# First masks made from spread lengths, weight groups sent whole, load waits moved to layer 1

## The diff under test

The masks of the first four tiles are made straight in M2 by DVE: lengths of these tiles are loaded as 8 rows, two matmuls spread them over the partitions, a product and a reduction pick each partition's own. All masks are stored in one go for the later tiles, and two of their four parts are made inside the tile loop. SP's queue sends weight groups whole, six token tiles ahead of the loop, and a group's biases right behind its weights. PE waits for a tile's tokens, weights and biases ahead of its layer 1, where it waited ahead of the score of the tile before. The large constants are issued ahead of the small ones, and the split of the second bias is done in four operations.

```diff
+M_DIRECT = 2 * TM
+        def loads_of_masks(group):
+
+            return group // RM + (group % RM >= M_DIRECT // TM)
...
+            sp.dma_start(lens8[:], lens.rearrange("(n u i) m -> n u i m", n=NC, i=NI)[0, :, 0, 0:M_DIRECT * NG]
+                         ).then_inc(lens_in, 16)
...
             load_biases(0, 1)
+            load_x(3)
+            for half in range(2):
+                spread_weights(1, half)
+            for part in range(2):
+                load_biases(1, part)
+            for t in range(4, RX):
+                load_x(t)
             sp.wait_ge(mask_ready, 1)
             for c in range(2):
-                sp.dma_start(mask_dram[c].rearrange("n t m -> t n m")[0:8],
-                             Mc[c:16:2].rearrange("p a g b m -> p (a g) (b m)")).then_inc(mask_stored, 16)
-            spread_weights(1, 0)
-            sp.wait_ge(mask_stored, 32)
-            for group in range(2):
-                load_masks(group)
-            for t in range(3, 5):
-                load_x(t)
-            spread_weights(1, 1)
-            for part in range(2):
-                load_biases(1, part)
-            for c in range(2):
-                sp.dma_start(mask_dram[c].rearrange("n t m -> t n m")[8:],
-                             Mc[16 + c:P:2].rearrange("p a g b m -> p (a g) (b m)")).then_inc(mask_stored, 16)
+                sp.dma_start(mask_dram[c].rearrange("n t m -> t n m"),
+                             Mc[c:P:2].rearrange("p a g b m -> p (a g) (b m)")).then_inc(mask_stored, 16)
             for s in range(NT):
                 if s % TM == 0 and 2 * TM <= s + TM < NT:
                     if s + TM >= RM * TM:
                         sp.wait_ge(sc_done, s + 2 * TM - RM * TM)
-                    if s + TM == 8:
-                        sp.wait_ge(mask_stored, 64)
+                    if s + TM == M_DIRECT:
+                        sp.wait_ge(mask_stored, 32)
                     load_masks(s // TM + 1)
-                if 5 <= s + 3 < NT:
-                    if s + 3 >= RX:
-                        sp.wait_ge(ttr_done, s + 4 - RX)
+                if RX <= s + 3 < NT:
+                    sp.wait_ge(ttr_done, s + 4 - RX)
                     load_x(s + 3)
-                group, half = s // TW + 1, s % TW
-                if 2 <= group and group * TW < NT and half < 2:
-                    if half == 0:
-                        sp.wait_ge(x2_done, s)
-                    spread_weights(group, half)
-                    load_biases(group, half)
+                group = s // TW + 1
+                if s % TW == 0 and 2 <= group and group * TW < NT:
+                    sp.wait_ge(x2_done, s)
+                    for half in range(2):
+                        spread_weights(group, half)
+                    for half in range(2):
+                        load_biases(group, half)
...
+            act.dma_start(big[:], cbig).then_inc(big_in, 16)
             act.dma_start(k8[:],
                           params[0:8, K_W8:K_W8 + 3].unsqueeze(0).to_broadcast([16, 8, 3])).then_inc(k8_in, 16)
-            act.dma_start(big[:], cbig).then_inc(big_in, 16)
...
+            def first_mask(t):
+                for b in range(2):
+                    for r in range(2):
+                        last = nc.vector.tensor_scalar(
+                            M2[:, t // TM, t % TM, (2 * b + r) * L:(2 * b + r) * L + L], iota[:],
+                            lens_at[:, b, t, r:r + 1], None, ALU.is_lt)
+                last.then_inc(first_masks, 1)
...
+            dve.wait_ge(lens_spread, 1)
+            for b in range(2):
+                ins = nc.vector.tensor_tensor(
+                    lens_sel[:, b], x1[:, 0, b * M_DIRECT * NG:(b + 1) * M_DIRECT * NG].rearrange("p (n g) -> p n g", g=4),
+                    big[:, C_M8:C_M8 + 64:16].unsqueeze(1).to_broadcast([P, 2 * M_DIRECT, 4]), ALU.mult)
+                ins.then_inc(lens_taken, 1)
...
-            masks(1, 4).then_inc(mask_ready, 1)
+            for t in range(2):
+                first_mask(t)
...
+            for t in range(2, M_DIRECT):
+                first_mask(t)
+            masks(1, 2)
...
+                if s == 1:
+                    masks(2, 3)
+                if s == 2:
+                    masks(3, 4).then_inc(mask_ready, 1)
...
-                pool.wait_ge(m_in[t // TM % RM], 16 * (t // TM // RM + 1))
+                if t < M_DIRECT:
+                    pool.wait_ge(first_masks, t + 1)
+                else:
+                    pool.wait_ge(m_in[t // TM % RM], 16 * loads_of_masks(t // TM))
...
+            pe.wait_ge(rows_ready, 1)
+            pe.wait_ge(lensf_ready, 2)
+            for b in range(2):
+                last = mm(x1[:, 0, b * M_DIRECT * NG:(b + 1) * M_DIRECT * NG], of_rows[:, b], lens8f[:], **whole)
+            last.then_inc(lens_spread, 1)
...
                     first_wait(turn)
+                    wait_for_loads(s, turn)
                     if s < TW:
-                        wait_for_loads(s)
                         pe.wait_ge(first_w, s + 1)
...
                     layer1_wide(s, 1)
-                    if TW <= s + 1 < NT:
-                        wait_for_loads(s + 1, turn)
```

More of the change, by code:

```diff
@@ L131, in build @@
         lensf = sb("lensf", [P, 4, NG])
+        lens8 = sb("lens8", [NU, M_DIRECT * NG], I32)
+        lens8f = sb("lens8f", [NU, M_DIRECT * NG])
+        of_rows = sb("of_rows", [NU, 2, P])
+        lens_sel = sb("lens_sel", [P, 2, 2 * M_DIRECT, 4])
+        lens_at = sb("lens_at", [P, 2, M_DIRECT, 2])
         iota = sb("iota", [P, L], BF16)
@@ L139, in build @@
         TS4 = sb("TS4", [AH1, 4, P])
-        cadd = sb("cadd", [P, AH2])
+        cadd = sb("cadd", [P, 4 * AH2])
         BDc = sb("BDc", [P, NG * AJ])
@@ L206, in build @@
         cb_first, cb_second, lensf_ready = sem("cb_first"), sem("cb_second"), sem("lensf_ready")
+        rows_ready, lens_spread, lens_taken, first_masks = (
+            sem(n) for n in ("rows_ready", "lens_spread", "lens_taken", "first_masks"))
         dve_chain = sem("dve_chain")
@@ L467, in _ @@
             ins.then_inc(bdc1_ready, 1)
+            ab = big[0:NU, C_E16:C_E16 + NU].rearrange("p (a b c) -> p b c a", a=2, b=2)
+            for b in range(2):
+                ins = nc.vector.tensor_copy(of_rows[:, b].rearrange("p (c a m) -> p c a m", c=2, a=2),
+                                            ab[:, b].unsqueeze(3).to_broadcast([NU, 2, 2, 32]))
+            ins.then_inc(rows_ready, 1)
+            def first_mask(t):
[5 more added lines that the diff above has]
+                last.then_inc(first_masks, 1)
             def masks(lo, hi):
@@ L494, in _ @@
                                         .to_broadcast([P, 2, 4, AH2])))
-            dve.wait_ge(lensf_ready, 1)
+            dve.wait_ge(lensf_ready, 2)
             masks(0, 1)
@@ L506, in _ @@
             dve.wait_ge(small_done, 1)
-            nc.vector.tensor_copy(cadd[:], x1[:, 1, 3 * AH2:4 * AH2])
+            nc.vector.tensor_copy(cadd[:].rearrange("p (g k) -> p g k", k=AH2),
+                                  x1[:, 1, 3 * AH2:4 * AH2].unsqueeze(1).to_broadcast([P, 4, AH2]))
             chain(nc.vector.tensor_copy(Dall[:, :, AH1:AJ], x1[:, 1, 0:3 * AH2].rearrange("p (m k) -> p m k", m=3)))
@@ L519, in _ @@
                 ins = nc.vector.tensor_tensor(
-                    Cf2[:, b].rearrange("p a r (g k) -> p (a r g) k", k=AH2),
-                    x2[:, b, 0:P].rearrange("p (n k) -> p n k", k=AH2),
-                    cadd[:].unsqueeze(1).to_broadcast([P, 16, AH2]), ALU.add)
+                    Cf2[:, b].rearrange("p r a m -> p a r m"), x2[:, b, 0:P].rearrange("p (a r m) -> p a r m", a=2, r=2),
+                    cadd[:].unsqueeze(1).unsqueeze(1).to_broadcast([P, 2, 2, 32]), ALU.add)
                 ins.then_inc(c2_evac, 1)
             dve.wait_ge(c2_evac, 2)
[L526 to L541, removed]
+            rest = Cf2[:].rearrange("p b r a m -> p (b r) (a m)")
+            of_c2 = [C3b[:].rearrange("p b r n m -> p (b r) n m")[:, :, part] for part in range(PARTS)]
+            chain(nc.vector.tensor_copy(of_c2[0], rest))
+            chain(nc.vector.tensor_tensor(rest, rest, of_c2[0], ALU.subtract))
+            chain(nc.vector.tensor_copy(of_c2[1], rest))
+            nc.vector.tensor_tensor(of_c2[2], rest, of_c2[1], ALU.subtract).then_inc(c3b_ready, 1)
+            dve.wait_ge(lens_taken, 2)
+            chain(nc.vector.reduce_sum(lens_at[:].rearrange("p b t r -> p (b t r)"),
+                                       lens_sel[:].rearrange("p b n g -> p (b n) g"), AX_X))
             dve.wait_ge(w2_in, 4 * 16)
@@ L648, in head_weights @@
                                         ALU.mult).then_inc(m_ready, 1)
-            pool.wait_ge(lens_in, 32)
+            pool.wait_ge(lens_in, 48)
+            nc.gpsimd.tensor_copy(lens8f[:], lens8[:]).then_inc(lensf_ready, 1)
             nc.gpsimd.tensor_copy(lensf[:], lens2[:]).then_inc(lensf_ready, 1)
@@ L839, in first_wait, with loads @@
```

(12 more changed lines are left out.)

## What the kernel has to compute

```python
def dice(x, alpha):
    p = jax.nn.sigmoid(x)
    return p * x + (1.0 - p) * alpha * x

def din_attention(target, seq, length, p):
    t = jnp.broadcast_to(target[:, None, :], seq.shape)
    inp = jnp.concatenate([t, seq, t - seq, t * seq], axis=-1)
    h = dice(inp @ p['aW1'] + p['ab1'], p['aal1'])
    h = dice(h @ p['aW2'] + p['ab2'], p['aal2'])
    score = (h @ p['aW3'] + p['ab3'])[..., 0]
    mask = jnp.arange(L, dtype=jnp.int32)[None, :] < length[:, None]
    score = jnp.where(mask, score, 0.0)
    return jnp.einsum('bl,bld->bd', score, seq)

def mlp(x, p):
    h = dice(x @ p['mW1'] + p['mb1'], p['mal1'])
    h = dice(h @ p['mW2'] + p['mb2'], p['mal2'])
    return jax.nn.sigmoid(h @ p['mW3'] + p['mb3'])
```

## Where the time went without the edit

| | before |
|---|---|
| median of 3 runs | 404.42 us (402.31 to 408.6) |
| profiled execution | 407.22 us, span 405.4 us |
| PE busy | 330.1 us (81%) |
| DVE busy | 250.3 us (62%) |
| POOL busy | 179.3 us (44%) |
| ACT busy | 173.3 us (43%) |
| share of the chain that ended last | PE 43%, SP's queue 21%, DMA 15%, DVE 9%, issue 8% |

### Profiler output for the unedited kernel

How to read it: one execution, slowest core, us unless ns; L and a number is a source line. 1 busy time by engine, 2 the same in 40 slices (tenths; PEclk the granted TensorE clock), 3 DMA queues, 4 the chain that set the end, 5 groups by cost and what they waited for, 6 DMA issues and landing times.

```text
span 405.4 us, 21261 instructions
## 1 busy us (share of the span) xinstructions
PE 330.1 (81%) x9058; PEld 213.8 (53%) x9058; DVE 250.3 (62%) x1250; ACT 173.3 (43%) x279; POOL 179.3 (44%) x205
## 2 busy tenths in 40 slices
PE   4671496789689799798799979979879979989964
PEld 3440254456366466465456645646556646656642
DVE  5861254467477567586657756737666757767762
ACT  1442053445355255455535535535435555555521
POOL 2606046255255545635655546535553562342420
PEclk9997589999899899999989999989999999999995
DMA  6539926747667767777857777766686786784000
GB/s 176 186 64 300 299 51 195 212 143 228 177 166 214 223 207 225 224 209 210 225 172 219 226 213 198 208 203 198 202 222 187 236 244 180 233 254 135 6 2 1
DMA packets 51409, 75.76 MB, mean 187 GB/s; under 512 B 36384, under 2 KB 38832, under 8 KB 51376
## 3 DMA queue, kind: packets, MB, share of 16 engines
q1 hardware_dynamic: 50512, 74.92, 63.7%
q10 hardware_dynamic: 864, 0.47, 0.6%
HBM read 67.12 MB, written 2.24 MB: 171 GB/s over the span
## 4 chain that ended last, share of the span: by engine, by line
PE 43%; SPq 21%; DMA 15%; DVE 9%; issue 8%; POOL 2%; ACT 0%; ACTq 0%; DVEq 0%; POOLq 0%
SPq L266 13%; PE x L743 8%; PE sc L779 8%; DMA cb<-bias_parts 7%; PE x L717 7%; DMA W<-Wc 6%; DVE junk L586 6%; PE x L764 5%; PE x L734 4%; PE sc L773 4%; SPq L256 3%; SPq L250 2%; POOL Hm L664 2%; PE x L710 2%; PE x L727 2%
## 5 line engine op out<-in xcount | busy, mean ns | idle before, releaser
L664 POOL TENSOR_TENSOR Hm<-H,M 128x800 f32<-128x800 f32 x64 | 110.2, 1722 | 195.0 <-issue 89.0
L586 DVE CUSTOM_DVE_ANT_0 junk<-sc,X 128x200 f32<-128x200 f32 x512 | 151.6, 362 | 61.2 <-PE sc L779 61.2
L401 ACT ACTIVATE G<-x 128x800 f32<-128x800 f32 x128 | 107.3, 838 | 169.4 <-PE x L717 163.1
L578 DVE SCALAR_TENSOR_TENSOR H<-x,ratio,G 128x400 f32<-128x400 f32 x128 | 75.2, 629 | 79.8 <-ACT G L411 79.8
L743 PE MATMUL x<-X,W 64*32 64x200 f32 x2048 | 82.7, 358 | 9.8 <-issue 6.3
L743 PEld LDWEIGHTS x<-X,W 64*32 64x32 f32 x2048 | 46.0, 143 | 54.7 <-issue 51.4
L411 ACT ACTIVATE G<-x 128x400 f32<-128x400 f32 x128 | 57.5, 501 | 34.3 <-PE x L764 34.3
L717 PE MATMUL x<-X,W 64*32 64x200 f32 x2048 | 66.3, 354 | 1.2 <-issue 1.2
L764 PE MATMUL x<-G,BD 64*32 64x400 f32 x1024 | 63.9, 503 | 1.7 <-issue 1.7
L779 PE MATMUL sc<-Hm,W3s 32*64 32x400 f32 x1024 | 57.7, 515 | 0.0
L773 PE MATMUL sc<-M,b3s 32*64 32x400 bf16 x512 | 24.3, 355 | 40.8 <-DMA cb<-bias_parts 14.3
(11 more groups left out here) (97 smaller groups left out, 139.1 us busy)
## 6 DMA issues: line engine op xcount, KB each, us to landing
X<-in_tokens_t SPq DMA_DIRECT2D x64, 800.0 KB, 5.7
M<-mask_rows SPq DMA_DIRECT2D x32, 400.0 KB, 4.5
W<-Wc SPq DMA_DIRECT2D x160, 36.0 KB
mask_rows<-Mc SPq DMA_DIRECT2D x2, 700.0 KB
cb<-bias_parts SPq DMA_DIRECT2D x42, 4.5 KB
cb<-bias_parts SPq DMA_DIRECT2D x40, 9.0 KB
bias_parts<-C3a SPq DMA_DIRECT2D x2, 192.0 KB, 3.1
big<-in_cbig ACTq DMA_DIRECT2D x1, 333.5 KB, 4.0
```

The source lines that it names most:

```text
L401: nc.scalar.activation(G1[:, s % 2, a].rearrange("p (n m) -> p n m", n=2), x1[:, :, 0:W2C], ACT.Silu).then_inc(silu1_done, 1)
L578: nc.vector.scalar_tensor_tensor(out=H2[:, t % 2, half], in0=x2[:, b, 0:W2C], scalar=ratio[:, A_2:A_2 + 1], in1=G2[:, t % 2, half], op0=AL ...
L586: last = nc.vector.tensor_tensor_reduce(out=junk[:, u], in0=sc[:, 2 * c + a, b * L:b * L + L], in1=X[:, t % RX, u * L:u * L + L], scale=1. ...
L664: nc.gpsimd.tensor_tensor(Hm[:, t % 2], H2[:, t % 2], M2[:, t // TM % RM, t % TM], ALU.mult).then_inc(hm_done, 1)
```

## Timing with the edit

New time over old: 0.885, so faster.

| | before | after |
|---|---|---|
| median | 403.37 us (4 runs, 401.18 to 408.6) | 356.35 us (4 runs, 355.34 to 357.25) |
| ratio | | 0.885, 95% interval 0.8793 to 0.8907 |
| span of the profiled execution | 405.4 us | 353.5 us |
| PE busy | 330.1 us (81%) | 323.5 us (91%) |
| PE in the chain that ended last | 43% | 88% |

The changed kernel is 47 us faster, where 21 had been forecast. The profiled execution of the kernel before (407.22 us) was 3.9 us above its median, so the two profiled spans lie 51.9 us apart. Where these are is read from three points of PE's work: the start of the loop (its first matmul, of layer 2's part that reads the tokens, which the code calls crossed), the last score, and the end.

The account below looks back on a forecast made before the run. PE was taken to bound the kernel once tiles flow, held up by tile 3's start and late loads of weights and biases. 404.4 - 9 (start) - 12 (steady work) = 383 us, range 372 to 393.

Parts of the forecast that it names:

- The direction, and what bounds the kernel: Whole kernel: PE bounds it once tiles flow, stopped by tile 3's start and late loads; faster by over 2%, chance 0.93.
- The start: Start of tile 3: its weights leave earlier, so it starts near 39.5 us in place of 48.4, 9 us saved.
- The pause at the loop's entry: Where PE enters its loop: a pause of 5.6 us with no named cause, kept since transfers still fill the DMA engines.
- The loop: Steady work from 60 us on: PE's waits for biases and weights ahead of a score shrink, 12 us saved.
- The base: Steady waits counted: 14.3 us for biases and 5.5 us for weights; 11.7 us for POOL's Hm left out.
- The share: Part of the steady waits for biases and weights taken as saved: 12 of the 19.8 us.
- The risk named on the other side: Tile 4's masks come late and hold the queue: start loses some 12 us more, steady gain shrinks to 4, giving 413 us.

## Afterwards

### Why the prediction was wrong

The main cause of the measured outcome, 403.4 to 356.4 us, is that a group's weights and biases no longer reach PE too late. Before, 18 waits in 20 groups cost 31.5 us of idle PE in the loop, and the lower clock behind five of them made the same matmuls 7.0 us longer; after, no wait is put down to a load. Two changes of the loop did it: the queue sends a group's weights and biases whole in place of in two halves a tile apart, and PE waits for them ahead of layer 1 in place of ahead of the score of the tile before. Both of them put into the kernel before, with its start and masks left old, gave 363.6 us of themselves, 6.7 us of that gain at the start of the loop.

- **The direction, and what bounds the kernel: right.** PE was forecast to be the bound, stopped at tile 3 and by late loads. After the change PE is 88% of the chain that ended last.
- **The start, 9 us forecast for tile 3 at 39.5 in place of 48.4 us: right in kind, too small by a quarter, 11.9 measured.** With the changed start alone, the two changes of the loop put back, the kernel took 396.8 us, a ratio of 0.973 or 11 us. PE came to the loop at 31.7 us, where the sum's 39.5 less 5.6 has 33.9; only one score, that of tile 0, stood ahead of it and not two. The pause at the loop's entry was kept at 5.6 us in the sum, because transfers would still fill the DMA engines, and it was 4.7 us with their share at 0.32 inside it. That it came so close is in part luck: of two other kernels with the same start, the one with halves put back had a pause of 1.8 us and the one with ten idle sends in a group 2.3 us. The shares of start and loop also overlap: with the old start and nothing but PE's wait moved the loop began at 41.5 us in place of 48.4, because the first score no longer stood behind tile 3's weights.
- **The loop, 12 us forecast: this step failed, 39.3 measured.** It took 12 of 19.8 us of waits. Three things were wrong with it.
  - *The base.* The 11.7 us that the profile puts down to POOL's Hm were left out as POOL's. They were waits for the same loads. In the one looked at in full, the Hm (the masked layer 2 that the score reads) had been done at 133.3 us, 4.9 us before PE went on; with only PE's wait for loads moved, all four disappeared from the loop. The base was 31.5 us.
  - *The share.* A share of 12 in 19.8 was a guess where a slack per group could be reckoned. A wait of 1.75 us goes when the data is needed 1.75 us later or comes that much sooner. Moving the wait behind the score and the crossed part of layer 2 gives 1.4 to 1.7 us (in the changed kernel from the score's start at 213.95 to layer 1's at 215.6 us). Sending the group whole ends its last send about 7.4 us after its first, where the halves took 7.5 to 9.5 us, 8.7 in the median. Either takes most of the waits, and together they give more than the waits needed: with the place of the wait put back alone the changed kernel took 359.2 us, with the halves put back alone 365.2 us, with both put back 396.8 us.
  - *The clock.* The sum had no term for it. The same 8688 matmuls of the loop took 303.8 us of busy time before and 296.8 after.
- **The risk named on the other side, late masks for tile 4: it did not come.** SP's queue waited 4.6 us for the mask store, once, and no wait of PE followed. It was near, though: with the halves put back alone the queue sent the last weights of the second group behind the start only at 52.4 us, ten us after the store had landed, and PE waited 5.0 us for them.

Lateness as such was put to the test: with ten sends that nobody reads between weights and biases, 3.2 us later and in the same order, the changed kernel took 379.2 us and waited for biases in 13 of the 20 groups, 0.8 us each. An estimate from this run gives the changed kernel 2.4 to 2.7 us of slack in a group; the kernel before lacked 1.75 in each of its 18 waits. By how much the old order also delayed the landing (its biases went behind 1.2 MB of tokens and masks in some groups) was not measured apart.

The Trainium skill, "DMA: Bandwidth & Descriptors", section "Rules for kernel authors", says to issue a DMA early and wait on its semaphore late. The runs agree and add a price: each of the two, the late wait and the sends made whole, was worth some 29 to 38 us here as long as the other was missing, and 1 to 9 us once it was there.

### What to carry to other kernels

Where a load arrives late in each round, reckon the slack of a round: last send after the event that frees the buffer, landing, and the moment of need. Two changes that each give that slack are not to be added up, and the gain ends at zero wait. Put a wait for the next round's data directly ahead of its first use, never ahead of work of this round that does not need it. Before a wait is left out of a sum because of the engine that it is named for, look up when that engine was done with what was needed, and which other semaphores the code waits for there.

### What the runs showed of the hardware that had not been expected

- The pause at PE's entry into its loop does not need full DMA engines, as had been thought possible. It lasted 5.6 us before and 4.7 us after; the stretches inside it, of the kernel before and of the changed one:

```profile
43.00:48.00 5.00, 0.00 (x0) 0.00 (x0) 2.29 (x16) 0.00 (x0) 0.00 (x0) 0.50 1.00 297
```

```profile
33.00:36.00 3.00, 0.00 (x0) 0.00 (x0) 3.00 (x15) 0.00 (x0) 2.58 (x5) 0.76 0.32 121
```

  The DMA share was 1.00 in the one and 0.32 in the other. It is no fixed size either: in the seven other kernels it lasted 1.8, 2.3, 4.7, 5.5, 5.5, 5.65 and 6.35 us. What it is, no run here shows.
- The time that a send takes in SP's queue does not go by bytes: in the kernel before 0.36 us in the median for 800 KB of tokens (0.33 to 1.57), 0.60 us for 36 KB of weights (0.59 to 1.06) and 0.64 us for 4.5 KB of biases; with ten idle sends in a group 0.25 us for 64 bytes, 0.32 us with the gap to the next.
- Waits of 2.3 to 3.3 us can bring the granted clock down, and need not. Behind five of six such waits the next tile ran at a mean granted clock of 0.72 and took 6.1 to 6.2 us, behind the sixth, 2.9 us long, it ran at 1.00 and took 4.6 us.
